# TensorE's steps written out, and VectorE's low parts taken from z in PSUM

## The edit

Three things change. TensorE's loop goes, and its steps are written out with constant waits. `DVE_LOW` moves from offsets 1, 6, 10, 15, 19, 23 to 12, 14, 16, 18, 20, 22, still six granules of three tiles in each step, and each of VectorE's low parts is issued two granules behind its product, not three. The products of these six granules go to `zps`, one PSUM buffer laid over layer 0's accumulators, in place of a slot of `z_full`; ScalarE and VectorE read them there. VectorE then waits, before such a product, for layer 0's accumulators to have been pooled and for its own last low part.

```diff
-DVE_LOW = {1, 6, 10, 15, 19, 23}
-LOW_LAG = 3
+DVE_LOW = {12, 14, 16, 18, 20, 22}
+LOW_LAG = 2
...
-    class Step:
...
-    def run_steps(engine, step, first, unroll, begin, end, last):
-
-        for i in range(begin, first):
-            step(Step(i))
-        assert (end - first) % unroll == 0
-        with engine.Fori(0, (end - first) // unroll) as turn:
-            for k in range(unroll):
-                step(Step(first + k, turn * unroll + (first + k)))
-        for i in range(end, last + 1):
-            step(Step(i))
...
+        zps = acc["B"][:, :, :].rearrange("p e n -> p (e n)")[:, 0:TG * COLS].rearrange("p (t c) -> p t c", t=TG)
...
+        def full_of(kind, i, q):
+
+            if (kind, i, q) in LOWD:
+                return zps
+            return zf[:, slot_of(kind, i, q), :, :]
...
-                act.activation(zh[0:k, s, 0:n, :], zf[0:k, s, 0:n, :], ACT.Copy).then_inc(zh_done, 1)
+                act.activation(zh[0:k, s, 0:n, :], full_of(*key)[0:k, 0:n, :], ACT.Copy).then_inc(zh_done, 1)
...
-                dve.tensor_tensor(zf[:, s, :, :], xps[:, 0:J, :],
+                if key in LOWD:
+
+                    dve.wait_ge(pooled_done, PHASE["B", min(i, BLOCKS - 2)])
+                    if LOWD[key] > 1:
+                        dve.wait_ge(low_dve, LOWD[key] - 1)
+                dve.tensor_tensor(full_of(*key), xps[:, 0:J, :],
                                   hr[:, k % HR_SLOTS, q % 2, :].unsqueeze(1).to_broadcast([P, J, COLS]),
                                   ALU.mult).then_inc(z_done, 1)
...
-                dve.tensor_tensor(zl[0:k, s, 0:n, :], zf[0:k, s, 0:n, :], zh[0:k, s, 0:n, :].bitcast(f32),
+                dve.tensor_tensor(zl[0:k, s, 0:n, :], full_of(*key)[0:k, 0:n, :], zh[0:k, s, 0:n, :].bitcast(f32),
                                   ALU.subtract).then_inc(low_dve, 1)
...
-                pe.wait_ge(zh_done, st.count(z))
+                pe.wait_ge(zh_done, Z[key])
                 if key in LOWP:
-                    pe.wait_ge(low_pool, st.count(lambda i: LOWP[kind, i, q]))
+                    pe.wait_ge(low_pool, LOWP[key])
                 else:
-                    pe.wait_ge(low_dve, st.count(lambda i: LOWD[kind, i, q]))
+                    pe.wait_ge(low_dve, LOWD[key])
...
-            def step(st):
+            for i in range(-1, BLOCKS + 1):
                 for o in range(OFFSETS):
                     kind, q = kind_at(o)
-                    if st.has(kind):
-                        granule(st, kind, q)
-
-            run_steps(pe, step, 2, 6, -1, BLOCKS - 2, BLOCKS)
+                    if exists(kind, i):
+                        granule(kind, i, q)
```

More of the change, by code:

```diff
@@ L444, in low_part @@
                 n, k = granule_tiles(kind, q), rows_of(kind, q)
-                pool.tensor_tensor(zl[0:k, s, 0:n, :], zf[0:k, s, 0:n, :], zh[0:k, s, 0:n, :].bitcast(f32),
+                pool.tensor_tensor(zl[0:k, s, 0:n, :], full_of(*key)[0:k, 0:n, :], zh[0:k, s, 0:n, :].bitcast(f32),
                                    ALU.subtract).then_inc(low_pool, 1)
@@ L720, in _, with granule @@
             pe.wait_ge(const_loaded, 16)
-            def granule(st, kind, q):
-                i = st.rep
+            def granule(kind, i, q):
                 if q == 0:
                     if exists(kind, i - 1):
-                        pe.wait_ge(pooled_done, st.count(lambda i: PHASE[kind, i - 1]))
+                        pe.wait_ge(pooled_done, PHASE[kind, i - 1])
                     if not exists(kind, i - 1):
@@ L731, in granule @@
                         pe.wait_ge(w_low, need)
-                z = lambda i: Z[kind, i, q]
-                key = (kind, i, q)
+                key = kind, i, q
                 s = slot_of(*key)
-                pe.wait_ge(zh_done, st.count(z))
+                pe.wait_ge(zh_done, Z[key])
                 if key in LOWP:
-                    pe.wait_ge(low_pool, st.count(lambda i: LOWP[kind, i, q]))
+                    pe.wait_ge(low_pool, LOWP[key])
                 else:
-                    pe.wait_ge(low_dve, st.count(lambda i: LOWD[kind, i, q]))
+                    pe.wait_ge(low_dve, LOWD[key])
                 last_q = q == LAST[kind]
```

## The program it belongs to

```python
for i in range(3):                                  # 200 units a layer
    z = jnp.einsum('bmd,bnd->bmnd', x, hidden).reshape(B, -1, D)
    cur = jnp.einsum('bcd,co->bod', z, Ws[i]) + bs[i][None, :, None]
    cur = jax.nn.relu(cur)
    if i != 2:
        hidden, direct = cur[:, :100, :], cur[:, 100:, :]
    else:
        direct = cur
    finals.append(direct)
result = jnp.sum(jnp.concatenate(finals, axis=1), axis=-1)
h = jnp.concatenate([result, dense_ctx], axis=1)
y = relu(relu(h @ W_top1 + b_top1) @ W_top2 + b_top2) @ W_top3
```

## Where the time went without the edit

| | |
|---|---|
| time, median of 3 | 2953.24 us (2952.84 to 2958.45) |
| profiled execution | 2950.31 us, span 2948.5 us |
| PE busy | 2713.9 us (92%), 17732 matmuls |
| VectorE (DVE) busy | 2394.1 us (81%) |
| GpSimd (POOL) busy | 2264.5 us (77%) |
| ScalarE (ACT) busy | 1524.9 us (52%) |
| granted TensorE clock, mean | 0.98 |
| DMA | 332.83 MB, mean 113 GB/s |

### Profiler output for the unedited kernel

The page is one execution under the profiler, slowest core; times in us unless marked ns, Lnnn a source line. Parts: engine busy times, 40 slices in busy tenths (PEclk is TensorE's granted clock), DMA queues, the critical chain, the costliest instruction groups (busy, mean ns, idle before and its releaser), DMA issues. The chain is left out here.

```text
span 2948.5 us, 53367 instructions
## 1 busy us (share of the span) xinstructions
PE 2713.9 (92%) x17732; PEld 2635.9 (89%) x17732; DVE 2394.1 (81%) x2721; ACT 1524.9 (52%) x2261; POOL 2264.5 (77%) x1376
## 2 busy tenths in 40 slices
PE   0599998999999999899989999999999999999998
PEld 0599998999999899899989998998999999999996
DVE  3499998987899799978879997997878778777872
ACT  1355554555555555555545555555555555555552
POOL 6388887887878778877877877877888778777873
PEclk9799999999999999999999999999999999999999
DMA  4544444355444444445534444444544444444430
GB/s 124 116 118 109 110 119 105 104 129 129 111 114 114 110 111 114 114 114 125 126 103 112 115 110 109 113 114 115 118 128 125 111 119 114 109 123 118 118 103 22
DMA packets 420338, 332.83 MB, mean 113 GB/s; under 512 B 209462, under 2 KB 336630, under 8 KB 419939
## 3 DMA queue, kind: packets, MB, share of 16 engines
q1 hardware_dynamic: 415055, 326.44, 42.9%
q0 software_dynamic: 4992, 2.57, 0.7%
HBM read 306.96 MB, written 21.89 MB: 112 GB/s over the span
## 5 line engine op out<-in xcount | busy, mean ns | idle before, releaser
L445 POOL TENSOR_TENSOR z_low<-z_full,z_high 128x768 fp32r<-128x768 f32 (+3 forms) x1216 | 2094.6, 1743 | 611.0 <-ACT z_high L479 590.6
L479 ACT ACTIVATE z_high<-z_full 128x768 fp32r<-128x768 f32 (+3 forms) x1600 | 1257.9, 792 | 1138.0 <-DVE z_full L645 589.5
L645 DVE TENSOR_TENSOR z_full<-x_spread,hidden_repeated 128x768 f32<-128x768 f32 x1280 | 1171.4, 947 | 183.1 <-issue 87.0
L747 PE MATMUL acc_C<-weights,z_high 128*128 128x400 f32 (+1 forms) x3968 | 1191.7, 367 | 44.7 <-DVE z_low L658 39.0
L747 PE MATMUL acc_A<-weights,z_high 128*128 128x400 f32 (+1 forms) x3968 | 1185.0, 365 | 30.2 <-DVE z_low L658 26.8
L749 PE MATMUL acc_C<-weights,z_low 128*128 128x200 f32 (+1 forms) x3968 | 1011.9, 255 | 0.0
L749 PE MATMUL acc_A<-weights,z_low 128*128 128x200 f32 (+1 forms) x3968 | 1011.6, 255 | 0.0
L658 DVE TENSOR_TENSOR z_low<-z_full,z_high 128x768 fp32r<-128x768 f32 (+1 forms) x384 | 832.1, 2167 | 56.4 <-ACT z_high L479 56.4
L747 PEld LDWEIGHTS acc_C<-weights,z_high 128*128 128x128 f32 (+1 forms) x3968 | 745.7, 188 | 75.0 <-DVE z_low L658 44.9
L747 PEld LDWEIGHTS acc_A<-weights,z_high 128*128 128x128 f32 (+1 forms) x3968 | 745.0, 188 | 51.1 <-issue 43.0
L749 PEld LDWEIGHTS acc_C<-weights,z_low 128*128 128x128 f32 (+1 forms) x3968 | 758.6, 191 | 0.0
(11 more groups left out here) (54 smaller groups left out, 458.5 us busy)
## 6 DMA issues: line engine op xcount, KB each, us to landing
hidden_repeated<-hidden_dram_B SPq DMA_DIRECT2D x320, 240.0 KB
hidden_repeated<-hidden_dram_A SPq DMA_DIRECT2D x320, 240.0 KB
x_shifted<-x_transposed_dram SPq DMA_DIRECT2D x192, 273.0 KB
x_repeated<-x_transposed_dram SPq DMA_DIRECT2D x384, 120.0 KB
hidden_dram_B<-hidden_transposed SPq DMA_DIRECT2D x256, 32.0 KB
hidden_dram_A<-hidden_transposed SPq DMA_DIRECT2D x256, 32.0 KB
x_repeated<-x_transposed_dram SPq DMA_DIRECT2D x128, 60.0 KB
x_three_times<-x_transposed_dram SPq DMA_DIRECT2D x192, 39.0 KB
```

The lines of the kernel that those rows point to most:

```text
L445: pool.tensor_tensor(zl[0:k, s, 0:n, :], zf[0:k, s, 0:n, :], zh[0:k, s, 0:n, :].bitcast(f32), ALU.subtract).then_inc(low_pool, 1)
L479: act.activation(zh[0:k, s, 0:n, :], zf[0:k, s, 0:n, :], ACT.Copy).then_inc(zh_done, 1)
L645: dve.tensor_tensor(zf[:, s, :, :], xps[:, 0:J, :], hr[:, k % HR_SLOTS, q % 2, :].unsqueeze(1).to_broadcast([P, J, COLS]), ALU.mult).then_ ...
L747: pe.matmul(acc[kind][:, e, 0:2 * UNITS], high, weights[0:k_high, w, :], start=(q == 0 and u == 0), stop=False)
```

## Expected

The prediction took TensorE to set the pace: 2953 us less 52 for the loop's jumps, less 50 for waits on VectorE, plus 5 for GpSimd gives 2856; 11 more off gives 2845 us, range 2815 to 2890.

## Measured

The edit saved 5.6% of the run time.

The kernel after takes 2790.99 us (median of 4, 2789.08 to 2792.17) where the kernel before takes 2954.62 us beside it: a ratio of 0.9444, 95% interval 0.9428 to 0.946, so 163.6 us less.

What follows compares the result with a forecast made beforehand.

Steps and rivals of the forecast that it cites:

- TensorE sets the pace, and its idle time is what can be won: Whole kernel: TensorE busy 2713.9 of 2948.5 us; from 330 to 2920 us its idle time is little more than listed waits.
- Nine jumps back at 5.8 us, 52 us: TensorE's loop of ten turns: nine waits opening layer 0, 5.8 us each, vanish when written out; 52 us off.
- Longer code costs nothing: TensorE's written-out steps: the loop body, thousands of instructions, already reads without such gaps, so longer code should cost nothing.
- TensorE's waits for VectorE's low parts, 50 us: TensorE's listed waits for VectorE's subtractions, 52.8 us, should become rare; 50 us off.
- The cause given for that term: VectorE's subtraction, with z in PSUM, falls from 2351 to near 950 ns, freeing about 1.4 us six times a step.
- GpSimd loses a little in the first half of a step, 5 us given back: Offsets 0 to 11: GpSimd loses about 1 us a step, recovered in the second half; 5 us added.
- The rival that GpSimd falls behind by 2 us in each step: First half of 64 steps: TensorE waits 128 us against 102 saved, about 2979 us; chance of slower 0.04.
- Another 11 us, from the first 330 us and from shorter waiting instructions: VectorE waits in the first 330 us and shorter waiting instructions may give 11 us more.

## Afterwards

### Why the prediction was right in direction and too small

The main cause of the measured 163.6 us (2954.6 to 2791.0 us) is twofold: TensorE no longer loses time at the nine jumps back of its loop, and VectorE's low parts (its six subtractions, `z_full` less `z_high`, in each step of the pipeline) no longer hold it in the 36 steps in which GpSimd also gathers embeddings. With TensorE's loop put back into the changed kernel it took 2867.3 us, so writing the steps out is worth 76.3 us once the low parts are moved. With the steps written out, moving VectorE's low parts to the new offsets, and that alone, took the kernel from 2897.9 to 2795.2 us, 102.7 us. Each of the two figures was measured with the other part in place, so they add up to more than 163.6 us; taken in turn from the kernel before, the steps written out gave 53.5 us and the offsets then 102.7. Putting z of these low parts in PSUM, with the shorter lag and the waits that it needs, brought only the last 4 us (2795.2 to 2791.0), a difference whose intervals overlap: with the lag and the waits but z still in SBUF the kernel took 2801.4 us. TensorE now does nearly every step in 41.15 us, and between the start and the last step it waits hardly 1 us for another engine.

- **TensorE sets the pace, and its idle time is what can be won.** The first half holds: idle time fell by 117.0 us. The second was the error that cost most. TensorE's busy time fell by 44.2 us as well, for the same matmuls, so a sum made from the rows of TensorE's waits alone had to come out small.
- **Nine jumps back at 5.8 us, 52 us.** The pause was read rightly and the term was mis-sized. After each pause the granted clock was 0.50, for 3.3 to 6.4 us of matmuls; behind the pause at 982 us, 17 matmuls took 4.83 us where 22 take 3.00 us at full clock. The step behind that jump was 43.49 us long in place of 41.15, without a wait in it. With the loop put back into the changed kernel, the idle time at the jumps was 57.7 us and the steps behind them were 18 us longer: 76 us in place of 52.
- **Longer code costs nothing.** Right: an undisturbed step takes 41.15 us in the loop and written out. The queue that brings TensorE's instructions even moved less, 2.38 MB after and 2.88 MB before, since at each jump back four blocks of 16 KB follow one another at less than 10 us, where the written-out program takes one about every 18 us.
- **TensorE's waits for VectorE's low parts, 50 us.** Mis-sized: the new low parts gave 84.1 us with the loop kept and 106.9 us with the steps written out. There are two reasons. The matmuls of a step with waits took longer as well: a step with gathers was 2.5 us longer than one without, 2.0 of it idle and 0.5 in busy time. And the jumps hid part of it: with the steps written out and nothing else, these waits rose from 65.8 to 86.6 us, because the step behind a jump, in which VectorE had been let catch up, now had them too. Mostly for this reason the two parts are worth more together (163.6 us) than one by one from the kernel before (53.5 us for the written-out steps, 84.1 us for the low parts).
- **The cause given for that term: with z in PSUM VectorE's subtraction falls from 2351 to about 950 ns, and so TensorE stops waiting.** This step failed, though its number was good (954 ns measured). With the steps written out, the new offsets and z still in SBUF, the subtraction took 1276 ns on the mean and the kernel 2795.2 us. What helps is where the low parts stand. At the old offsets they fell among GpSimd's low parts; a subtraction of VectorE with both operands in SBUF was held until a whole run of GpSimd's was over (5.15 us beside a run of three), and in steps with gathers, where GpSimd runs late and without gaps, the six took 16.57 us and left VectorE busy 40.24 of 43.66 us. With the gathers inside the steps left out, the kernel before took 75.1 us less, and nearly all its steps between the jumps fell to 41.15 us though its low parts still took 1474 ns. At the new offsets only the first of the six meets a long run, they take 7.74 us a step, and VectorE is busy 31.37 of 41.15 us. Whether PSUM at the old offsets would have been enough was not tried.
- **GpSimd loses a little in the first half of a step, 5 us given back.** Nothing was given back: after the start TensorE waits about 1 us for GpSimd in the whole run. The rival that GpSimd falls behind by 2 us in each step is out; GpSimd's subtraction even became shorter, 1845 ns against 1919.
- **Another 11 us, from the first 330 us and from shorter waiting instructions.** The first half holds and was small: TensorE began in the kernel after at 305.1 us the step that it had begun at 321.5 us, 16 us earlier. The second gave nothing, as undisturbed steps took 41.15 us before and after.
- **The range, 2815 to 2890 us.** It was built around the listed waits and allowed only 30 us beyond the forecast. The length of an undisturbed step was in the trace of the kernel before: 41.15 us, in steps without gathers. Sixty of them in place of the 60 steps from 189 to 2809 us (2620 us) give 2469 us, 151 us less. The kernel after took 2471 us for these sixty, and 11.5 us less for the steps ahead of them and behind them: together the 161.2 us by which the span fell.

### What to carry to other kernels

Look in the trace for the periods that run undisturbed and count every other period against them; the difference holds what no row of waits shows, such as a lowered clock behind a pause and longer busy time in a step that has waits. When two engines hold each other up, ask first in which periods TensorE suffers from it, and whether a shift in the order takes the clash away; here moving six subtractions did by itself what a new place in PSUM was meant to do. Each part of a double change is best tried from both ends, since a pause that goes may have been hiding the other part's cost.

### What the hardware showed that was not expected

- VectorE's subtraction of two SBUF operands waited through a run of three GpSimd subtractions (it took 5.15 us and ended 0.82 us after the run) and through the rest of a run of seven (3.02 us). Where VectorE's began first it took 0.94 us, and GpSimd's three took 7.68 us. With one operand in PSUM VectorE's took 0.96 us in the middle of GpSimd's run. The Trainium skill, page "SBUF — State Buffer", sections "SBUF: two separate sides" and "Who interferes with whom", says that a VectorE instruction with two SBUF inputs contends with a GpSimd instruction that reads SBUF, that the one that starts first has the shared ports for its whole instruction, and that, outside VectorE's two-port modes, one with at most one SBUF input does not contend. The traces agree on who is held and on PSUM; on the length they go further, since VectorE did not get its turn between two of GpSimd's instructions that followed each other without a gap.
- A jump back in TensorE's program cost 4 to 7.7 us of idle time each time, and no gap of that kind stands inside the six steps of a turn. In the kernel before, the DMA records of the trace show a block of 16384 bytes on the instruction queue inside each of the nine pauses, and the first matmul 1.5 to 1.8 us after it has landed; in the pause from 981.79 to 987.17 us the block takes from 984.35 to 985.51 us. The Trainium skill, page "Runtime: NRT & Kernel Launch", section "Instruction fetch mechanics", says that a taken branch to code outside the window that is held makes the engine fetch it before it goes on. The trace agrees: the pauses stand at the jumps alone, each with such a block in it, and written out they are gone.
- Behind each of the nine pauses of the kernel before (4.5 to 7.3 us) TensorE's granted clock was 0.50 in place of 1.00, for 3.3 to 6.4 us of matmuls. In the kernel with its steps written out and nothing else changed, two waits of 2.7 and 2.5 us (at 1423 and 2116 us) were each followed by 3.4 us at 0.50 as well. The waits of about 1 us for VectorE left it at 1.00.
